# Splitting the rows into high and low parts by sequence, with a longer warm-up, ahead of a recurrent scan

**Trace summary.** How to read it: one execution, slowest core, us unless ns; L and a number is a source line. 1 busy time by engine, 2 the same in 40 slices (tenths; PEclk the granted TensorE clock), 3 DMA queues, 4 the chain that set the end, 5 groups by cost and what they waited for, 6 DMA issues and landing times.

```text
span 572.9 us, 12552 instructions; the slowest of 8 cores (566.9 to 572.9 us)
## 1 busy us (share of the span) xinstructions
PE 519.5 (91%) x4856; PEld 419.0 (73%) x4880; DVE 466.0 (81%) x866; ACT 353.1 (62%) x838; POOL 230.6 (40%) x159
## 2 busy tenths in 40 slices
PE   7979799999968987699999989889899999989796
PEld 7869799999956675366776656668766767666686
DVE  5999999999999787988888966568888888866353
ACT  3837676767542555577777666657387678746342
POOL 1015376342252645546554420426554455501111
PEclk8979899999997998899999999999999999989899
DMA  6992100000002000000000002000100000000001
GB/s 193 211 304 96 46 21 1 2 1 2 2 1 84 12 1 9 20 20 20 20 20 20 2 20 84 2 0 12 28 10 20 20 21 20 20 2 1 1 1 37
DMA packets 13404, 20.18 MB, mean 35 GB/s; under 512 B 3097, under 2 KB 8610, under 8 KB 13346
## 3 DMA queue, kind: packets, MB, share of 16 engines
q1 hardware_dynamic: 13346, 19.38, 12.3%
HBM read 13.81 MB, written 0.52 MB: 25 GB/s over the span
## 4 chain that ended last, share of the span: by engine, by line
PE 41%; DVE 13%; ACT 8%; issue 6%; POOL 1%; ACTq 0%; DVEq 0%; POOLq 0%
PE bank L1345 6%; PE bank L1076 6%; PE bank L740 4%; ACT early L1508 4%; PE bank L1774 3%; PE bank L1375 2%; PE bank L1348 2%; PE bank L732 2%; PE bank L1417 2%; PE bank L1331 2%; DVE nmax L1652 2%; PE bank L1394 2%; PE bank L1362 1%; PE bank L1782 1%; PE bank L1094 1%
## 5 line engine op out<-in xcount | busy, mean ns | idle before, releaser
L1508 ACT ACTIVATE early<-bank,nmax 128x512 f32<-128x512 f32 (+3 forms) x128 | 66.2, 525 | 79.6 <-PE bank L1076 40.0
L624 PE MATMUL bank<-w,turned 128*128 128x128 f32 x576 | 73.6, 283 | 3.1 <-issue 3.1
L624 PEld LDWEIGHTS bank<-w,turned 128*128 128x128 f32 x576 | 70.6, 199 | 4.2 <-issue 3.2
L1652 DVE TENSOR_REDUCE nmax<-bank 128x2 f32<-128x1024 f32 (+1 forms) x64 | 51.2, 821 | 26.4 <-PE bank L1348 26.2
L472 ACT ACTIVATE turned<-bank,b 128x256 f32<-128x256 f32 x144 | 56.6, 480 | 22.0 <-PE bank L611 22.0
L765 POOL TENSOR_TENSOR work<-work,sint 128x512 f32<-128x512 f32 x28 | 37.2, 1344 | 74.6 <-ACT work L750 74.6
L113 POOL TENSOR_TENSOR nrm<-nrm,minus_half 128x16 f32<-128x16 f32 x16 | 58.9, 3684 | 4.5 <-DVE nrm L774 3.2
L565 POOL TENSOR_TENSOR acc<-acc,ys 128x256 f32<-128x256 f32 x32 | 26.9, 841 | 59.8 <-ACT ys L482 59.6
L1605 POOL TENSOR_TENSOR early<-v,rsum 128x512 f32<-128x512 f32 x16 | 27.2, 1701 | 54.5 <-DVE rsum L1659 54.5
L611 PE MATMUL bank<-xH,w1H 128*128 128x256 f32 x144 | 43.7, 304 | 0.0
L1076 PE MATMUL bank<-early 128*64 128x512 f32 (+3 forms) x256 | 41.5, 445 | 0.4 <-DVE kL L106 0.4
(11 more groups left out here) (290 smaller groups left out, 1470.0 us busy)
## 6 DMA issues: line engine op xcount, KB each, us to landing
v2s<-v SPq DMA_DIRECT2D x30, 130.0 KB, 2.3
w_raw<-in_w SPq DMA_DIRECT2D x3, 768.0 KB, 10.2
w<-in_w SPq DMA_DIRECT2D x3, 768.0 KB, 7.9
early<-early SPq DMA_DIRECT2D x8, 128.0 KB, 3.1
wqkv_raw<-in_wqkv SPq DMA_DIRECT2D x1, 768.0 KB, 5.5
turned<-in_wqkv SPq DMA_DIRECT2D x1, 768.0 KB, 4.8
x<-in_x SPq DMA_DIRECT2D x2, 256.0 KB, 4.0
woT<-in_woT SPq DMA_DIRECT2D x1, 512.0 KB, 9.4
```

The costliest lines, as they stand in the source:

```text
L624: ins = e.matmul(m["bank"][:, 4 + i % 2, n * P:(n + 1) * P], m["hact"][:, i % 2, f, n * P:(n + 1) * P], m["w2"][:, x, f, :], start=(f == 0 ...
L1508: ins = e.activation(m["p1"][:, h, KOFF[k]:KOFF[k] + KLEN[k]], m["bank"][:, FS + h, AT[k]:AT[k] + KLEN[k]], ACT.Exp, bias=m["nmax"][:, p % ...
L1652: ins = e.tensor_reduce(m["nmax"][:, p % 2, k, :], m["bank"][:, FS:FS + 2, AT[k]:AT[k] + KLEN[k]], AX.X, ALU.max, negate=True)
```

**Starting point.**

| what | value |
|---|---|
| time, median of 3 runs | 575.93 us (575.54 to 576.0) |
| the profiled execution's own time | 574.72 us |
| its span, slowest core (core 2) | 572.9 us |
| spans of cores 0 to 7 | 568.3, 568.5, 572.9, 572.3, 570.5, 572.8, 572.5, 566.9 us |
| first transpose on TensorE, cores 0 to 7 | 8.70, 9.15, 9.58, 8.83, 8.86, 9.48, 9.78, 9.14 us |
| first instruction of the scan, cores 0 to 7 | 31.89, 31.86, 32.76, 31.93, 31.83, 32.70, 32.94, 32.38 us |
| PE busy, DVE busy, ACT busy (core 2) | 519.5, 466.0, 353.1 us |

**Reference program.**

```python
xn = layernorm(x)                              # x: 16 x 512 x 128
q, k, v = xn @ Wq.T, xn @ Wk.T, xn @ Wv.T      # 16 heads of 8
k = k / max(norm(k), 1e-12)
# scan over tokens:  M = M - alpha*(M k) k^T + beta * v k^T
probs = softmax(xn @ Wg)                       # top 2 of 8 experts
hpre = einsum('th,ehf->tef', xn, W1) + b1      # experts, and a shared one
out = x + scan_attention(q, k, v) @ Wo.T * silu(experts(xn))
```

**Patch.** ScalarE makes the high part of each sequence by itself, straight from the PSUM bank of its transposes, right behind the eviction of `xnT`. VectorE makes the low part of sequence 0 ahead of the first weights' parts, and that of sequence 1 behind them. A bank of the ring is reused when both reads of it are done. The number of warm-ups at the very beginning goes from 46 to 56.

```diff
-WARM_UPS = (46, 8, 24, 24)
+WARM_UPS = (56, 8, 24, 24)
...
+        def wait_high(e, at):
+
+            if at < NB:
+                e.wait_ge(z["x_high"], at + 1)
...
+            def rows_low(i):
+                e.wait_ge(z["x_high"], i + 1)
+                split(e, m["xH"][:, i * T:(i + 1) * T], m["xL"][:, i * T:(i + 1) * T], m["xnT"][:, i]).then_inc(z["x_low"], 1)
+
+            e.wait_ge(z["taken"], 1)
+            rows_low(0)
             e.wait_ge(z[w1_loaded[0]], 16)
             e.tensor_copy(m["w1H"][:, w_chunks[0], :], m["w1_raw"][:, 0]).then_inc(z["w1_high"], 1)
             e.wait_ge(z["w1_high"], 1)
             split(e, m["w1H"][:, w_chunks[0], :], m["w1L"][:, w_chunks[0], :], m["w1_raw"][:, 0]).then_inc(z["w1_low"], 1)
-            e.wait_ge(z["x_high"], 1)
-            split(e, m["xH"][:], m["xL"][:], m["xnT"][:].rearrange("p i t -> p (i t)")).then_inc(z["x_low"], 1)
+            e.wait_ge(z["taken"], NB)
+            for i in range(1, NB):
+                rows_low(i)
...
             for i in seqs:
                 take(m["xnT"][:, i], "xnT", i).then_inc(z["taken"], 1)
-            wait_taken(e, "xnT", NB - 1)
-            e.activation(m["xH"][:], m["xnT"][:].rearrange("p i t -> p (i t)"), ACT.Copy).then_inc(z["x_high"], 1)
+                take(m["xH"][:, i * T:(i + 1) * T], "xnT", i).then_inc(z["x_high"], 1)
...
                     e.wait_ge(z["taken"], at - ring + 1)
+                    wait_high(e, at - ring)
...
-                    e.wait_ge(z["x_low"], 1)
+                    e.wait_ge(z["x_low"], NB)
...
-            e.wait_ge(z["x_low"], 1)
+            e.wait_ge(z["x_low"], NB)
```

**Effect.** Slower: a run takes 2.3% more time than it did.

The changed kernel took 588.75 us (median of 6 runs, 588.19 to 590.5) against 575.52 us for the kernel before (6 runs, 575.07 to 576.0): a ratio of 1.0226, 95% interval 1.0211 to 1.0241. It is slower by 13.2 us. The profiled execution took 588.19 us at a span of 586.4 us.

A forecast was written before the change was run, and what follows sets the result against it. VectorE alone was taken to pace the 33 of 573 us up to the scan. Gains of 0.2 to 0.5 us on cores 2, 5 and 6 and some 0.9 us lost on core 3 cancel: 575.8 us, range 573.8 to 577.5.

The forecast's parts named there:

- The start of the scan moves by tenths: Scan (L409) on VectorE: 0.2 to 0.5 us earlier on cores 2, 5 and 6, some 0.9 us later on core 3.
- the split into two groups of cores: Ahead of the transposes: cores 2, 5 and 6 have an idle gap and gain; cores 0, 1, 3 and 4 have none.
- Nothing but VectorE sets the pace: Stretch up to the scan, 33 of 573 us: scan and experts' matmuls move one for one with VectorE's start of the scan.
- can only move its tenths: Limit on the change's effect: only tenths of the 33 us stretch ahead of the scan can move.
- should keep the clock up: Ten more warm-ups, 1.5 us, ahead of the transposes hold TensorE's clock; projections end about 1.4 us earlier.
- The strongest way to a slower time: Longer warm-up delays an otherwise slow core by 1.4 us, later low-clock stretches fall worse: 577.4 us; chance of slower 0.20.

**Why the prediction was wrong.**

It said 575.8 us (573.8 to 577.5), no change; measured were 588.75.

**The start of the scan moves by tenths: borne out, though not core by core.** The prediction expected the scan on VectorE to start 0.2 to 0.5 us earlier on cores 2, 5 and 6, where TensorE had idled ahead of the transposes, and some 0.9 us later on a core like 3, where it had not, and so no change in sum. Core 2 went from 32.76 to 32.53 us and core 3 from 31.93 to 32.90, but core 5 stayed (32.70 to 32.72) and core 6 gained 0.9. Such moves also come without any edit: in a second traced execution of the kernel before, core 5 started its scan at 31.00 us, and the cores at half clock in the projections were 3, 4 and 6 in place of 2, 5, 6 and 7. So the split into two groups of cores was read from one draw. The sum is as forecast: with the whole change and a 0.4 us wait put back into TensorE's projections the kernel took 575.65 us against 575.67 of the kernel before beside it, and in executions in which no clock fell each half of the change alone, the ten added warm-ups or the split by sequence, was within 0.2% of the kernel before (0.9986 and 1.0000).

**"Nothing but VectorE sets the pace", so the change "can only move its tenths": the step that failed.** The prediction let the change act on the time only by the start of the scan, and counted the granted clock only as a gain, up to the end of the projections: ten more warm-ups "should keep the clock up". It was up for six microseconds, 1.00 on all eight cores from 9 to 15 us, where four had been at 0.50 around 11 to 14 us. What the clock does behind the projections stands in its sum at nothing. On six cores it went to 0.81 at 16 us and did not rise above that until about 175 us. The experts' matmuls on TensorE, which run beside the scan, then start 0.133 us apart in place of 0.12 (256 columns), TensorE does 782 instead of 868 matmuls in the same 104 us, and it goes on to its next work 14.0 us later (core 0), although VectorE ends the scan's stage 2.3 us earlier. So on these cores TensorE sets the pace and not VectorE. Pairs with this fall have a median span of 585.6 us and the others 572.5 over the six runs of the changed kernel: 13.1 us, against the 13.2 measured. That fall of the clock is the main cause, and the windows show it: core 2, which runs the same program in the same execution without it, does 867 matmuls in those 104 us and spans 569.0 us.

**The strongest way to a slower time was named, and far too small.** It was a core that starts 1.4 us later, with "the later low-clock stretches falling worse": 577.4 us. What happened is one low stretch of 160 us, of which the trace of the kernel before has no sign: from 70 to 160 us every core of it is at 1.00.

**What in the change brings the fall.** Each half makes it more frequent. On one chip the kernel before had a fallen pair, two neighbouring cores both with a mean clock under 0.94, in 4 of 29 executions, 56 warm-ups alone in 8 of 14 and the split alone in 7 of 12. The whole change had one in all ten executions in which it was timed, six in the first measurement and four on another chip, beside a kernel before that had none in the first measurement (575.07 to 576.0 us) and 3 of 7 in the second.

By which of its effects each half does it is not shown. Both take away short waits of TensorE: the longer warm-up idle time ahead of the transposes (1.75 us on the slowest core), the split the wait of 0.36 us in the midst of the projections. In favour of the waits is that both halves together, with the projections made to wait 0.4 us, had a fallen pair in 2 of 12 executions on the chip where the kernel before had one in 4 of 29. Executions of 585 to 592 us, like the measured ones, are there 0 of 29 for the kernel before, 7 of 14 and 6 of 12 for its two halves and 0 of 12 with the wait, but this line was drawn after the fact, and one execution with the wait took 592.07 us. A difference like that between 2 of 12 and the 7 of 12 of the split alone comes by chance about one time in eleven (an exact test), and the whole change without the wait did not run on that chip. Two more results speak against a simple rule. With 56 warm-ups alone most cores keep their wait (five of eight in a trace), yet a pair fell in 8 of 14 executions, and in another trace of it a core fell with the 0.36 us wait in its projections. With the split and 16 warm-ups TensorE idled 4.1 to 5.4 us ahead of the transposes, and a pair fell in five of six.

**What stays open.** Why either half makes the fall more frequent, and what distinguishes the pairs that fall from those that do not. Half a clock in the projections is no protection: with the split and 16 warm-ups one of the fallen cores was at 0.50 from 11 to 14 us. And on one chip the kernel before had a fall in all seven of its executions, and either half alone, or the whole change with zeros in its warm-ups, did no better there.

A fall of this kind is in the Trainium skill: "TensorE: Matmul & The Clock Gate", Part 1, tells of a peak-current limiter that takes TensorE to 13/16 of its clock, 0.8125. The level agrees with the 0.81 of these rows; what pulls the clock down here no run shows. One thing does not agree: the page has the whole die fall, and here pairs of cores fall one by one (cores 2 and 3 stayed up in the profiled execution while 0 and 1 of the same die fell). The page also says that all-zero operands do not trip the limiter. No run here tests that: with zeros in the warm-ups pairs fell in all five executions, but the projections behind the warm-ups had real data.

**What to carry to other kernels.**

On eight cores what happens to the clock at 16 us can set the time of a stage that ends near 160 us: look at the granted clock of every core and window after a change, not at the slowest core's busy shares, and do not say that a tidier start can only move tenths while an engine beside the paced one is nearly full (TensorE was busy 101.35 of 104 us). Where a kernel has three levels in its windows (1.00, 0.81, 0.50) count executions and pairs of cores, since one profile shows one draw. And a short wait on TensorE that costs nothing may be worth a trial: with 0.4 us of it the whole change took 575.65 us, the time of the kernel before, with a fall in 2 of 12 executions, though that the wait did it is not shown.

**What the runs showed of the hardware that was not expected.**

- The granted clock can fall to 0.81 in pairs of neighbouring cores (0 and 1, 2 and 3, 4 and 5, 6 and 7) within 0.3 us of each other; in the profiled runs this came between 14 and 18.4 us.
- Once down it did not rise above 0.81 for 158 to 162 us, on any of the 30 fallen cores in the six traces that have one, whether it fell at 14.2 or at 18.4 us: neither after an idle stretch of 5 us, nor after stretches at 0.50 between 30 and 49 us, nor in 104 us of experts' matmuls. Yet in the kernel before all eight cores ran the same matmuls at 1.00 from 70 to 160 us (from 46 to 150 us core 0 was busy 101.35 of 104 us).
- Some executions were far longer, with mean clocks of about 0.80 on a pair: 631.33 and 634.47 us with one half of the change, 633.65 us with 16 warm-ups. The kernel before reached 612.72 us, with 0.84 on a pair.
- The frequency differs from chip to chip: the kernel before had a fallen pair in 7 of 7 executions on one, in 3 of 7 and in 4 of 29 on two others.
- The clock column of these profiles can say 1.00 where the clock cannot have been up: core 7 with the split and 16 warm-ups stands at 1.00 from 12 to 17 us, though its sixteen projection matmuls took 5.71 us, against 3.9 us where the clock was up and 5.26 us on a core at 0.50.
